# Scan of the state-space layer: the state update as eight scalar-tensor-tensor steps on VectorE, without the product on GpSimd

## The chip, the cores and the metric

The kernel runs on one core of one Trainium2 chip. The metric is the device time of one execution in microseconds; three executions of the kernel before gave 640.06 us as their median (634.88 to 642.98). One further execution was taken by the hardware profiler: it took 643.1 us, and its span from the first instruction to the last is 641.3 us. All rows below come from that one.

## The reference

The program is a small model of two layers on 2048 tokens (two sequences of 1024) of width 256. Layer 0 is an attention that acts on each token alone, then a mixture of eight experts. Layer 1 is a Mamba-2 style state-space layer, then a gated MLP with Hadamard-transformed weights. The change lies in the state-space layer, whose scan carries a state from chunk to chunk (the reference's chunks are 32 tokens long, the kernel's tiles 128, which is the same sum cut in other places):

```python
decay_chunk = jnp.exp(segsum(chunk_sums))
new_states = jnp.einsum('bhzc,bchpn->bzhpn', decay_chunk, states)
states_prev = new_states[:, :-1]
Y_off = jnp.einsum('bclhn,bchpn,bhcl->bclhp', Ch, states_prev, state_decay_out)
Y = (Y_diag + Y_off).reshape(b, l, h, p) + x * Dskip[None, None, :, None]
```

Written tile by tile, for each of 8 heads: state = state * (decay of this tile and head) + (what this tile adds). The decay is one number for a head and a tile; the state of a head is 128 x 64, of all heads 128 x 512.

## The kernel before

The scan walks over 16 tiles of 128 tokens. Tiles of the two sequences alternate, so that there are two states, `S0` and `S1`, and tile j works on state j mod 2 and so meets the state that tile j-2 left. Each of the five engines runs its own list of stages through the helper `scan_loop`: at step j an engine does each of its stages for tile j minus that stage's lag, in a written order. Steps 0 to 5 are written out, steps 6 to 11 run as a loop of two steps (three times round), the rest is written out again, with pieces of the next stage put beside it. Engines wait for each other by semaphores alone, so an engine's order is the program's.

Per tile k, in the names of the program:

- TensorE: `pe_segments` (L547, L548), `pe_diag` (L556, 8 products with `Mt` and `xdt` into bank 3), `pe_cb` of the next tile (L562, into bank 0), then `pe_state`: L566 multiplies the old state into bank 4, L571 forms from `xw` what the tile adds to the state, in bank 5. Transposing and projecting earlier tiles (L577, L408 to L410) stand in the same step. `pe_diag` of tile k+1 overwrites bank 3 and so waits until VectorE's L1015 has read it for tile k.
- VectorE: `dve_mix` makes `Mt` (L996, waits for L562), then `dve_sums`: L1008 (bank 4 times the out-decay), L1012 (the new state, from `Sd` and bank 5), L1015 (adds bank 3); then `dve_yT` (L1030), `dve_skip` (L1020, adds `xD`), `dve_gate` (L1026, times the gate `zs`).
- GpSimd: `pool_x` makes `xdt` (L788) and `xw` (L792) two steps ahead; `pool_rows` makes `Sd` (L803, the state times its decays) and `xD` (L804).
- ScalarE copies and exponentiates (L731, L737, L748, L752, L743); SyncE loads two short rows a tile.

In the last four steps VectorE's list gets extra work: L990 (output rows of the first tiles, both operands in SBUF), statistics of the next norm (L1540). When GpSimd has made its last `xD` (tile 15), SyncE loads the first weights of the MLP (L1266) into the room that the scan's buffers held. The last `xD` waits for L1020 of tile 13, since it uses the same buffer. ScalarE's next item, `w1_high` (L703), waits for that load, and behind it on ScalarE stand the copies of the last tiles.

The last two tiles of the walk leave no state (`carries` is false for them), so 14 tiles update one.

Of the kernel before, what the change touches and what calls it, by code (L numbers as in the profile page):

```python
# [5 lines left out]
ALU = mybir.AluOpType  # L6
# [28 lines left out]
DI, NH, HP, NS, CONV = 512, 8, 64, 128, 4  # L35
CONV_TILES = (DI + 2 * NS) // P
D_IN = 2 * DI + 2 * NS + NH
NB = 2
# [13 lines left out]
def build_program(nc, x, consts, wq, bq, wkv, bkv, gate_t, w_gu_t, w_down_t, sw_gu_t, sw_down_t, w_in, conv_w,  # L52
# [4 lines left out]
    with ExitStack() as ctx:  # L57
        def sem(name):
            return ctx.enter_context(nc.semaphore(name))

        def sb(name, shape, dt=F32, where=ctx):
            return where.enter_context(nc.sbuf_tensor(name, shape, dt))
# [27 lines left out]
        def region(allocate, size):  # L90

            with ExitStack() as r:
                base = nc.sbuf_base
                got = allocate(r)
                assert nc.sbuf_base - base <= size, (allocate.__name__, nc.sbuf_base - base, size)
            return got
# [103 lines left out]
        with ExitStack() as r:  # L200
# [11 lines left out]
            ex3 = sb("ex3", [P, 3, NT, NH], F32, r)  # L212
# [19 lines left out]
            xdt, xw, xD, Sd, S, ya, yg = region(state_region, 30000)  # L232
# [62 lines left out]
        s_xdt, s_xD, s_Sd, s_xw = sem("x_dt"), sem("x_D"), sem("state_decayed"), sem("x_weighted")  # L295
        s_yd, s_off, s_st, s_ya, s_S = sem("y_diag"), sem("y_off"), sem("state_add"), sem("y_sums"), sem("state")
# [81 lines left out]
        def need(eng, semaphore, value):  # L378

            if not isinstance(value, int) or value > 0:  # L380
                eng.wait_ge(semaphore, value)
# [21 lines left out]
        def bc(ap, shape):  # L403
            return ap.broadcast_to(shape)
# [30 lines left out]
        carries = lambda j: not isinstance(j, int) or j < NT - NB  # L435
# [169 lines left out]
        def tile_of(j, b):  # L605

            return b * (NT // NB) + (j // NB if isinstance(j, int) else (j - b) // NB)
# [146 lines left out]
        def mamba_pool(pool):  # L754
            g = nc.gpsimd
            pool.wait_ge(s_z, NT)
            pool.wait_ge(s_xbc, CONV_TILES * NC)
            pool.wait_ge(s_segc, 5)
            for b in range(NB):
                if b:  # L760
                    pool.wait_ge(s_segc, 5 + 3 * b)
                g.tensor_copy(RH[b][:], bc(head_of[:].rearrange("p (h o) -> p h o", o=1), [P, NH, P])).then_inc(s_segc, 1)
                g.memset(LH[b][:], 0.0).then_inc(s_segc, 1)
                pool.wait_ge(s_segc, 5 + 3 * b + 2)
                g.memset(LH[b][FLAT], 1.0).then_inc(s_segc, 1)
            pool.wait_ge(s_segc, 5 + 3 * NB)
            scan_loop(pool, ((0, pool_x), (1, pool_rows)))
# [9 lines left out]
        def pool_x(pool, j, b):  # L777
            g = nc.gpsimd
            one = bass.ds(tile_of(j, b), 1)
            rows = [P, NH, HP]  # L780
            per_head = lambda ap: bc(ap.rearrange("p o h -> p h o"), rows)
            x_rows = xs[:, one].rearrange("p o h d -> p (o h) d")
            if isinstance(j, int) and j == 0:
                pool.wait_ge(s_xs, NT)
                pool.wait_ge(s_silu, CONV_TILES * NC)
                pool.wait_ge(s_wst, 1)
            need(pool, s_yd, j - 1)
            g.tensor_tensor(xdt[b][:], x_rows, per_head(dts[:, 1, one, :]), ALU.mult).then_inc(s_xdt, 1)  # L788
            if not carries(j):
                return  # L790
            need(pool, s_st, j - 1)
            g.tensor_tensor(xw[b][:], x_rows, per_head(dts[:, 4, one, :]), ALU.mult).then_inc(s_xw, 1)  # L792

        def pool_rows(pool, j, b):
            g = nc.gpsimd
            one = bass.ds(tile_of(j, b), 1)
            rows = [P, NH, HP]
            per_head = lambda ap: bc(ap.rearrange("p o h -> p h o"), rows)
            x_rows = xs[:, one].rearrange("p o h d -> p (o h) d")
            need(pool, s_ya, 3 * (j - 1))  # L800
            if carries(j):
                pool.wait_ge(s_S, j + NB - 1)
                g.tensor_tensor(Sd[b][:], S[b][:], per_head(ex3[:, 2, one, :]), ALU.mult).then_inc(s_Sd, 1)  # L803
            g.tensor_tensor(xD[b][:], x_rows, bc(head_row[:, 1, :].rearrange("p (h o) -> p h o", o=1), rows), ALU.mult).then_inc(s_xD, 1)  # L804

        def combine(dve, t, k):
# [9 lines left out]
        def mamba_dve(dve):  # L816
# [124 lines left out]
            for b in range(NB):  # L941
                v.memset(S[b][:], 0.0).then_inc(s_S, 1)
            scan_loop(dve, ((1, dve_mix), (2, dve_sums), (3, dve_yT), (2, dve_skip), (2, dve_gate)),
                      {NT - 4: mlp_first_var, NT - 3: mlp_first_out, NT - 2: mlp_first_out2, NT - 1: mlp_first_stats, NT: mlp_first_moments, NT + 1: mlp_first_scale, NT + 2: mlp_first_low})

# [52 lines left out]
        def rows_y(b):  # L998
            return ya[b][:].rearrange("p (h d) -> p h d", d=HP)

        def dve_sums(dve, j, b):

            v = nc.vector
            one = bass.ds(tile_of(j, b), 1)
            bank3 = lambda i: banks[i][:].rearrange("p (h d) -> p h d", d=HP)
            dve.wait_ge(s_off, j + 1)
            need(dve, s_sq, j - 1)
            v.tensor_tensor(rows_y(b), bank3(4), bc(ex3[:, 0, one, :].rearrange("p o h -> p h o"), [P, NH, HP]), ALU.mult).then_inc(s_ya, 1)  # L1008
            if carries(j):
                dve.wait_ge(s_st, j + 1)  # L1010
                dve.wait_ge(s_Sd, j + 1)
                v.tensor_tensor(S[b][:], Sd[b][:], bank3(5), ALU.add).then_inc(s_S, 1)  # L1012
            dve.wait_ge(s_ya, 3 * j + 1)
            dve.wait_ge(s_yd, j + 1)
            v.tensor_tensor(rows_y(b), rows_y(b), bank3(3), ALU.add).then_inc(s_ya, 1)  # L1015
# [1090 lines left out]
```

## Time and profile before

| | |
|---|---|
| three executions, median (range) | 640.06 us (634.88 to 642.98) |
| profiled execution, its span | 643.1 us, 641.3 us |
| busy: TensorE, VectorE, ScalarE, GpSimd | 540.0, 444.8, 304.8, 178.6 us |
| state added on VectorE (L1012) | 14 times, 678 ns each |
| state times decay on GpSimd (L803) | 14 times, 1055 ns each |
| mean granted clock of TensorE | 0.928 |

The scan lies between about 375 and 490 us of the span. A timeline row is start, duration, engine, line and operation, result and operands, shape, and in brackets how long the engine had been idle and what ended that. Starts and durations of neighbouring VectorE instructions overlap a little (an instruction's record ends after the next one has begun), so a chain of them is read from start to start. PEld is TensorE's weight load; its row begins before that of the products.

### The profile page before, as it was taken

What the parts mean: (1) busy time and instruction counts of PE and PEld (TensorE: products, weight loads), DVE (VectorE), ACT (ScalarE), POOL (GpSimd) and SP (SyncE); (2) the same over time, 40 slices, a digit from 0 to 9 for tenths busy, and PEclk for the clock granted to TensorE, in tenths of its full rate; (3) what the DMA queues carried; (4) which work ended last, traced back from release to release, by engine and by line L of the source; (5) the groups of instructions that cost most, each with busy time, mean ns of one, the idle gap of its engine ahead of it and who ended that gap; (6) DMA issues with size and microseconds to landing.
All of it is one profiled execution on the core that took longest, in us unless ns stands there. A gap on an engine that the chain in (4) does not pass through costs nothing.

```text
span 641.3 us, 9647 instructions
## 1 busy us (share of the span) xinstructions
PE 540.0 (84%) x3062; PEld 444.7 (69%) x3071; DVE 444.8 (69%) x989; ACT 304.8 (48%) x647; POOL 178.6 (28%) x172
## 2 busy tenths in 40 slices
PE   1941684798889999879889869999995999999997
PEld 1840353687778787758678646777775867989897
DVE  5889999764555456696895939888995886465331
ACT  2472351354455443477776744455655545152320
POOL 0157321533342053152300057676720000000000
PEclk9985695998999999898898859999997999999999
DMA  8300620333333241120100000000051000000001
GB/s 302 107 23 33 147 69 1 93 104 85 98 110 95 82 158 35 31 66 9 58 1 1 2 9 2 3 2 2 4 150 49 0 1 0 32 4 1 33 1 66
DMA packets 24678, 33.14 MB, mean 52 GB/s; under 512 B 4944, under 2 KB 20144, under 8 KB 24640
## 3 DMA queue, kind: packets, MB, share of 16 engines
q1 hardware_dynamic: 15616, 18.24, 9.2%
q0 software_dynamic: 3408, 9.31, 5.4%
q10 hardware_dynamic: 5616, 5.11, 2.3%
q8 instruction: 21, 0.34, 0.2%
q14 instruction: 17, 0.14, 0.1%
HBM read 23.25 MB, written 9.40 MB: 51 GB/s over the span
## 4 chain that ended last, share of the span: by engine, by line
PE 63%; DVE 23%; ACT 6%; issue 5%; DMA 2%; SPq 0%; POOL 0%; POOLq 0%; ACTq 0%; DVEq 0%
PE bank L408 15%; PE bank L410 14%; PE bank L409 14%; PE bank L556 4%; DVE cv L836 3%; DVE xhat L1563 3%; DVE stats L1540 2%; PE bank L1990 2%; PE bank L1876 2%; PE bank L2016 2%; PE bank L566 2%; PE bank L571 2%; DVE X L813 1%; PE bank L2005 1%; DMA w_raw<-in_w_t 1%
## 5 line engine op out<-in xcount | busy, mean ns | idle before, releaser
L1876 PE MATMUL bank<-K,xhat 128*128 128x128 f32 x128 | 26.8, 343 | 50.9 <-DVE xhat L1563 50.9
L1330 POOL DMA_INDIRECT gx<-normed_rows,row_i x39 | 38.5, 988 | 81.4 <-PE bank L1990 55.5
L1876 PEld LDWEIGHTS bank<-K,xhat 128*128 128x128 f32 x128 | 18.2, 165 | 58.8 <-issue 47.1
L1338 POOL DMA_INDIRECT xs<-slots_out,slot_i x32 | 36.0, 1125 | 70.8 <-DVE X L813 41.2
L408 PE MATMUL bank<-xTh,w1h 128*128 128x512 f32 x128 | 51.9, 405 | 1.1 <-DVE xTl L1585 1.0
L410 PE MATMUL bank<-xTh,w1l 128*128 128x512 f32 x128 | 49.9, 390 | 0.0
L409 PE MATMUL bank<-xTl,w1h 128*128 128x512 f32 x128 | 49.9, 390 | 0.0
L836 DVE SCALAR_TENSOR_TENSOR cv<-xin,cw,cv 128x512 f32<-128x512 f32 x51 | 39.4, 776 | 11.2 <-ACT cv L619 11.0
L1142 DVE TENSOR_TENSOR stage<-stage,bank 128x512 f32<-128x512 f32 x32 | 22.0, 687 | 36.1 <-ACT stage L1099 35.9
L1099 ACT ACTIVATE stage<-bank 128x512 f32<-128x512 f32 x32 | 19.1, 598 | 58.3 <-PE bank L410 58.3
L408 PE MATMUL bank<-w2h,hh 128*128 128x256 f32 x128 | 36.5, 285 | 0.7 <-DVE w2l L1138 0.7
L408 PE MATMUL bank<-guh,gxh 128*128 x78 | 29.1, 373 | 9.3 <-DVE gxl L1821 9.2
L409 PE MATMUL bank<-w2l,hh 128*128 128x256 f32 x128 | 36.2, 283 | 0.0
L410 PE MATMUL bank<-w2h,hl 128*128 128x256 f32 x128 | 36.2, 283 | 0.0
L556 PEld LDWEIGHTS bank<-xdt,Mt 128*128 128x128 f32 x256 | 32.4, 201 | 5.1 <-issue 3.3
L556 PE MATMUL bank<-xdt,Mt 128*128 128x64 f32 x256 | 32.2, 281 | 1.8 <-DVE ya L1015 1.8
L1563 DVE TENSOR_SCALAR xhat<-X,mv,rstd 128x256 f32<-128x256 f32 x64 | 30.4, 534 | 0.5
L1371 ACT ACTIVATE xTh<-bank 128x512 fp32r<-128x512 f32 x32 | 17.8, 599 | 26.7 <-PE bank L1876 26.7
L408 PEld LDWEIGHTS bank<-xTh,w1h 128*128 128x128 f32 x128 | 24.0, 188 | 7.7 <-DVE xTl L1585 1.2
L1481 ACT ACTIVATE e_act<-bank 128x176 f32<-128x176 f32 x39 | 12.4, 318 | 34.8 <-PE bank L410 34.8
L996 DVE TENSOR_TENSOR Mt<-Em,bank 128x1024 f32<-128x1024 f32 x16 | 19.5, 1218 | 12.7 <-PE bank L562 9.9
L409 PEld LDWEIGHTS bank<-xTl,w1h 128*128 128x128 f32 x128 | 24.0, 188 | 5.7 <-issue 1.0
(309 smaller groups left out, 1780.7 us busy)
## 6 DMA issues: line engine op xcount, KB each, us to landing
slots_out<-yo ACTq DMA_DIRECT2D x39, 128.0 KB, 1.7
gul<-in_w_gu_t SPq DMA_DIRECT2D x4, 704.0 KB, 8.8
X<-in_x SPq DMA_DIRECT2D x4, 512.0 KB, 6.4
normed_rows<-xhat SPq DMA_DIRECT2D x4, 512.0 KB, 4.6
w_raw<-in_w_t SPq DMA_DIRECT2D x4, 512.0 KB, 7.5
out<-X SPq DMA_DIRECT2D x4, 512.0 KB, 2.9
stage<-in_w_in SPq DMA_DIRECT2D x2, 644.0 KB, 5.0
d1l<-in_w_down_t SPq DMA_DIRECT2D x2, 512.0 KB, 5.9
```

The lines of the kernel that those rows point to most:

```text
L408: nc.tensor.matmul(o, ah, bh, start=first, stop=False)
L409: nc.tensor.matmul(o, ah, bl, start=False, stop=False)
L410: return nc.tensor.matmul(o, al, bh, start=False, stop=last)
L556: last = nc.tensor.matmul(banks[3][:, h * HP:(h + 1) * HP], Mt[b][:, h, :], xdt[b][:, h, :], start=True, stop=True)
L836: v.scalar_tensor_tensor(cv[slot(n)][:], xin[slot(n)][:, k:k + CH], cw[:, m, k:k + 1], cv[slot(n)][:], ALU.mult, ALU.add).then_inc(s_conv, 1)
L996: nc.vector.tensor_tensor(Mt[b][:], Em[:], bc(banks[0][:, 0:P].rearrange("p (o l) -> p o l", o=1), [P, NH, P]), ALU.mult).then_inc(s_Mt, 1)
L1099: a(h_act[n % 3][:], banks[n % 2][:], ACT.Silu).then_inc(s_hact, 1)
L1142: v.tensor_tensor(h_act[n % 3][:], h_act[n % 3][:], banks[2 + n % 2][:], ALU.mult).then_inc(s_hm, 1)
L1330: g.indirect_dma_start(gx[j % 4][:], None, xn_dram, bass.IndirectOffsetOnAxis(row_i[:, j:j + 1], 0)).then_inc(s_gx[j % 4], 16)
L1338: g.indirect_dma_start(got[t % 4][:, k, :], None, ys_dram, bass.IndirectOffsetOnAxis(slot_i[:, k, t:t + 1], 0)).then_inc(s_got[t % 4], 16)
L1563: nc.vector.tensor_scalar(xhat[:, t, :], X[:, t, :], mv[:, t, 0:1], rstd[:, t:t + 1], ALU.subtract, ALU.mult).then_inc(s_xhat, 1)
L1876: last = nc.tensor.transpose(norm_bank(n, k)[:, i * P:(i + 1) * P], xhat[:, c * TPC + i, k * P:(k + 1) * P], ident)
```

## The change

The product on GpSimd goes. On VectorE the one addition over 128 x 512 becomes eight instructions over 128 x 64, one for each head, each of which multiplies the state by that head's decay (a column of `ex3`, one number for each partition) and adds the part of bank 5, in place in `S`. The wait for `Sd` goes with it. On GpSimd the wait for the sums that stood in `pool_rows` now stands in `pool_x` ahead of `xw`, for tiles that carry a state, and for one tile later than before in the step: at step j it was L1020 of tile j-3, it is now L1020 of tile j-2.

```diff
@@ pool_x
             need(pool, s_st, j - 1)
+            need(pool, s_ya, 3 * (j - 1))
             g.tensor_tensor(xw[b][:], x_rows, per_head(dts[:, 4, one, :]), ALU.mult).then_inc(s_xw, 1)
@@ pool_rows
-            need(pool, s_ya, 3 * (j - 1))
-            if carries(j):
-                pool.wait_ge(s_S, j + NB - 1)
-                g.tensor_tensor(Sd[b][:], S[b][:], per_head(ex3[:, 2, one, :]), ALU.mult).then_inc(s_Sd, 1)
+            if not carries(j):
+                need(pool, s_ya, 3 * (j - 1))
             g.tensor_tensor(xD[b][:], x_rows, bc(head_row[:, 1, :].rearrange("p (h o) -> p h o", o=1), rows), ALU.mult).then_inc(s_xD, 1)
@@ dve_sums
                 dve.wait_ge(s_st, j + 1)
-                dve.wait_ge(s_Sd, j + 1)
-                v.tensor_tensor(S[b][:], Sd[b][:], bank3(5), ALU.add).then_inc(s_S, 1)
+                for h in range(NH):
+                    last = v.scalar_tensor_tensor(S[b][:, h, :], S[b][:, h, :], ex3[:, 2, one, h:h + 1].rearrange("p o h -> p (o h)"), bank3(5)[:, h, :],
+                                                  ALU.mult, ALU.add)
+                last.then_inc(s_S, 1)
```

VectorE's list, one step written out behind the loop, before (`ex` is `ex3`; the names are result and operands):

```order
L1008 TENSOR_TENSOR ya<-bank,ex 128x512
L1012 TENSOR_TENSOR S<-Sd,bank 128x512
L1015 TENSOR_TENSOR ya<-ya,bank 128x512
L1030 TENSOR_TENSOR yTl<-bank,yTh 128x512
L1020 TENSOR_TENSOR ya<-ya,xD 128x512
L1026 TENSOR_TENSOR yg<-ya,zs 128x512
```

and now:

```order
L1007 TENSOR_TENSOR ya<-bank,ex 128x512
L1011 SCALAR_TENSOR_TENSOR S<-S,ex,bank 128x64 x8
L1016 TENSOR_TENSOR ya<-ya,bank 128x512
L1031 TENSOR_TENSOR yTl<-bank,yTh 128x512
L1021 TENSOR_TENSOR ya<-ya,xD 128x512
L1027 TENSOR_TENSOR yg<-ya,zs 128x512
```

Eight short instructions stand ahead of the addition of bank 3 (L1015 before, L1016 now). Inside the loop of steps 6 to 11 each of the eight has a register instruction (`L1011 ISA`) ahead of it, which sets the place of its decay; L1012 had none.

GpSimd's list, one step written out behind the loop, with what each waits for, before:

```order
L788 TENSOR_TENSOR xdt<-xs,dts 128x512 [waits y_diag]
L792 TENSOR_TENSOR xw<-xs,dts 128x512 [waits state_add]
L803 TENSOR_TENSOR Sd<-S,ex 128x512 [waits state,y_sums]
L804 TENSOR_TENSOR xD<-xs,head_row 128x512
```

and now:

```order
L788 TENSOR_TENSOR xdt<-xs,dts 128x512 [waits y_diag]
L793 TENSOR_TENSOR xw<-xs,dts 128x512 [waits y_sums,state_add]
L803 TENSOR_TENSOR xD<-xs,head_row 128x512
```

`Sd` is gone, and the wait for VectorE's sums (`y_sums`) stands one instruction earlier, ahead of `xw`.

## Rows read from the trace of the kernel before

**Rows 1.** The page, chain that ended last: shares of the span by engine.
```profile
PE 63%; DVE 23%; ACT 6%; issue 5%; DMA 2%; SPq 0%; POOL 0%; POOLq 0%; ACTq 0%; DVEq 0%
```

**Rows 2.** Stretches of the scan: busy us (instructions) by engine, granted clock, DMA.
```profile
394.00:454.00 60.00, 59.72 (x392) 47.15 (x395) 53.31 (x67) 30.55 (x85) 41.94 (x38) 1.00 0.01 3
454.00:482.00 28.00, 26.82 (x177) 21.09 (x177) 26.15 (x43) 15.48 (x36) 11.44 (x10) 1.00 0.35 101
```

**Rows 3.** Timeline of one tile inside the loop: TensorE, VectorE and GpSimd.
```profile
432.28 1.97 PEld L556 LDWEIGHTS bank<-xdt,Mt 128*128 128x128 f32 x16
...
434.86 1.22 DVE L996 TENSOR_TENSOR Mt<-Em,bank 128x1024 f32<-128x1024 f32 x1 [0.72 <-PE bank L562]
...
435.36 1.02 PE L571 MATMUL bank<-xw,cur 128*128 128x512 f32 x2
...
436.57 1.04 POOL L792 TENSOR_TENSOR xw<-xs,dts 128x512 f32 x1 [0.81 <-PE bank L571]
436.60 0.68 DVE L1012 TENSOR_TENSOR S<-Sd,bank 128x512 f32<-128x512 f32 x1
...
437.19 0.68 DVE L1015 TENSOR_TENSOR ya<-ya,bank 128x512 f32<-128x512 f32 x1
...
437.57 1.04 POOL L803 TENSOR_TENSOR Sd<-S,ex 128x512 f32<-128x512 f32 x1
...
438.39 0.77 DVE L1020 TENSOR_TENSOR ya<-ya,xD 128x512 f32<-128x512 f32 x1
...
438.57 1.49 POOL L804 TENSOR_TENSOR xD<-xs,head_row 128x512 f32<-128x512 f32 x1
...
438.74 1.97 PEld L556 LDWEIGHTS bank<-xdt,Mt 128*128 128x128 f32 x16
...
439.31 1.30 DVE L1026 TENSOR_TENSOR yg<-ya,zs 128x512 f32<-128x512 f32 x1
```

**Rows 4.** Instructions of line L556: who kept them waiting (us, times).
```profile
  DVE ya L1015: 1.8, 3
```

**Rows 5.** Timeline at the start of the scan: L1015 of tile 0, L556 of tile 1.
```profile
387.06 0.68 DVE L1015 TENSOR_TENSOR ya<-ya,bank 128x512 f32<-128x512 f32 x1
...
387.86 1.86 PEld L556 LDWEIGHTS bank<-xdt,Mt 128*128 128x128 f32 x16 [1.07 <-issue]
```

**Rows 6.** Timeline of VectorE: short instructions followed directly by another.
```profile
119.14 0.20 DVE L1827 TENSOR_TENSOR eg<-e_act,bank 128x48 f32<-128x48 f32 x1
119.25 0.33 DVE L1828 TENSOR_TENSOR eg<-e_act,bank 128x176 f32<-128x176 f32 x1
...
299.69 0.48 DVE L813 SCALAR_TENSOR_TENSOR X<-xs,gates,X 128x256 f32<-128x256 f32 x1
300.08 0.75 DVE L836 SCALAR_TENSOR_TENSOR cv<-xin,cw,cv 128x512 f32<-128x512 f32 x1
```

**Rows 7.** Instructions of line L1026: the register instruction ahead of it, in ns.
```profile
L1026 DVEq FUSED_REGOPS  x6: 65/65/71, 413.3 to 445.7; - x6
```

**Rows 8.** Timeline of the scan's last steps: VectorE, GpSimd, ScalarE.
```profile
454.16 1.22 DVE L996 TENSOR_TENSOR Mt<-Em,bank 128x1024 f32<-128x1024 f32 x1 [0.64 <-issue]
...
458.49 1.41 DVE L1026 TENSOR_TENSOR yg<-ya,zs 128x512 f32<-128x512 f32 x1
...
460.03 1.67 DVE L990 SCALAR_TENSOR_TENSOR X<-xhat,rms,X 128x256 f32<-128x256 f32 x2
...
471.59 0.68 DVE L1020 TENSOR_TENSOR ya<-ya,xD 128x512 f32<-128x512 f32 x1
472.30 0.69 DVE L1026 TENSOR_TENSOR yg<-ya,zs 128x512 f32<-128x512 f32 x1
...
472.35 1.55 POOL L804 TENSOR_TENSOR xD<-xs,head_row 128x512 f32<-128x512 f32 x1 [3.30 <-DVE ya L1020]
...
482.47 2.00 ACT L703 ACTIVATE w1h<-w_raw 128x1024 fp32r<-128x1024 f32 x2 [3.06 <-DMA w_raw<-in_w_t]
```

**Rows 9.** Chain of waits at the end of the scan: start, duration, what.
```profile
474.42 8.03 DMA w_raw<-in_w_t
```

## The prediction, made before the changed kernel ran

> **What bounds the scan now.** I read the chain of waits first: TensorE holds 63% of it, VectorE 23% [rows 1]. Then the stretches: from 394 to 454 us TensorE is busy 59.72 of 60 us, VectorE 53.31, GpSimd 41.94; from 454 to 482 us VectorE is busy 26.15 of 28 [rows 2]. So the scan has a middle in which TensorE never stops, and an end in which VectorE hardly does. A change that lengthens VectorE's list and shortens GpSimd's must be priced in each stretch by itself.
>
> The timeline of one tile says how much room VectorE has in the middle [rows 3]. From one L556 to the next (432.28 to 438.74) a tile takes 6.46 us, and that is TensorE's own work. Beside it runs a ring through VectorE: L556 starts, L562 follows, and `Mt` starts 2.58 us later (434.86); the state update starts 1.74 us after that (436.60); it holds VectorE for 0.59 us, until L1015 starts (437.19); L1015 lasts 0.68 us; and L556 of the next tile may start 0.12 us after L1015 ends (387.74 to 387.86 at the start of the scan, where it did wait) [rows 5]. With U for the time of the state update, the ring is 2.58 + 1.74 + U + 0.68 + 0.12 = 5.12 + U. With U = 0.59 it is 5.71 us, 0.75 us inside TensorE's 6.46. **U may grow to 1.34 us before the middle pays anything.**
>
> **What one head costs.** No row before has the new instruction (128 x 64, one operand in PSUM, one scalar per partition). What counts is the step from one start to the next. Below: a 128 x 48 instruction with an operand in PSUM and no scalar per partition has its successor 0.11 us later (119.14 to 119.25) [rows 6]; 16 more elements at 0.6 us for 512 add about 0.02, so 0.13 for 64. Above: a scalar-tensor-tensor with such a scalar over 128 x 256 has its successor 0.39 us after its start (299.69 to 300.08) and lasts 0.48 [rows 6]. An element costs 1.05 ns (L996 over 1024 lasts 1.22 us, L1012 over 512 lasts 0.68) [rows 3]: the 48 wide ones leave 0.06 us of fixed cost in 0.11 us (0.112 - 0.050), the 256 wide ones 0.12 us in 0.39 (0.39 - 0.267). So the scalar seems to cost 0.06 us more, and one head is 0.067 + 0.12 = 0.19 us from start to start; its whole duration would be 0.48 - 0.20 = 0.28. I take 0.19, because L813 is the same operation with the same kind of scalar; the ends are 0.13 and 0.28. **U = 8 x 0.19 = 1.52 us, 0.93 more than now.** Inside the loop each head also has a register instruction ahead of it, of the kind that takes 65 ns ahead of L1026 [rows 7]; VectorE's queue can issue it while the head before runs 0.19 us, so I price it at nothing; if it were not covered, a head would be 0.26.
>
> The Trainium skill, VectorE: DVE Perf Modes, "The TRN2 errata", says that a part of the cost that does not depend on size falls due for every instruction, and advises tiles of at least 512 elements: a rule against this change. By its 58 cycles for operands in SBUF a head would be (58 + 64) / 0.96 GHz = 0.127 us, as an estimate, and the sum that of rival A below. The 48 wide row agrees with those 58 cycles, the 256 wide one with a scalar shows twice as much.
>
> **The change part by part.**
> *Product on GpSimd removed.* 14 products of 1.04 us in the rows (437.57) [rows 3]. Nobody waited for them: VectorE starts L1012 directly behind its predecessor. On the path they cost nothing, but they set where `xD` falls.
> *The wait moved ahead of `xw`.* `xw` started 0.19 us after L571 (436.38 to 436.57) [rows 3]; it now starts after L1020 of the same tile, about 2.5 us later (438.39 + 0.77 against 436.57). Behind it on GpSimd stand `xD` and `xdt`; the three together are 3.1 us of 6.46. L571 of two tiles on uses `xw`, so nobody comes to wait. Cost: nothing.
> *Lock between VectorE and GpSimd.* L1026 multiplies two SBUF tensors. It takes 1.30 us beside an `xD` of 1.49 (439.31 against 438.57) [rows 3], and 0.69 us where it started first, ahead of an `xD` that then needed 1.55 (472.30 against 472.35) [rows 8]. In these rows one waits for the whole of the other, and the first to start goes first. The Trainium skill, SBUF — State Buffer, "SBUF: two separate sides", calls the pair of ports that the two engines share an exclusive lock; these rows agree. Now GpSimd is released by L1020's end, as in that last row, and L1026 starts 0.03 us after L1020's end outside the loop against GpSimd's 0.08 [rows 8]; inside, 0.15 (439.16 to 439.31) against GpSimd's 0.19 after L571 [rows 3]. So L1026 should go first and be 0.69 everywhere, 0.6 us less a tile.
>
> **The sum**, against the profiled execution of 643.1 us (3.0 us above the median of the three):
> 1. Start. L556 waits for L1015 three times in the whole scan [rows 4], twice at its start. There each update is on the path: 2 x 0.93, less 0.1 for the shorter L1026: +1.8 us.
> 2. Middle, 9 tiles: the ring becomes 5.12 + 1.52 = 6.64, 0.18 above TensorE's 6.46: +1.6 us.
> 3. End. From 454.16 VectorE does not wait until the last L1020 that matters (tile 13, 471.59) [rows 8]. Three updates: +2.8. L1026 at 458.49 falls from 1.41 to 0.69, L1020 by 0.08: -0.8. Two L990 took 1.67 us beside GpSimd's work; alone they would be 0.39 + 0.48 = 0.87, and if both `xw` and `xD` now get ahead of them 2.8: I take +0.2, bounds -0.8 and +1.1. Together +2.2 us.
> 4. Behind it nothing absorbs this: L1020 of tile 13 releases the last `xD`, that the load of the MLP's weights (8.03 us) [rows 9], and ScalarE stands still 3.06 us for that load [rows 8].
>
> Sum: 1.8 + 1.6 + 2.2 = +5.6 us; on the median 640.06 + 5.6 = **645.7 us**, 0.9% slower. A change under 2% (12.8 us) is within what a measurement of this kernel tells from nothing; the three runs alone span 8 us.
>
> **Rivals.**
> *A. Eight heads cost hardly more than one update (not slower).* If the scalar is free, a head is 0.13, U = 1.04, inside 1.34: the middle pays nothing, the start 2 x 0.45 - 0.1 = 0.8, the end 3 x 0.45 - 0.8 - 0.8 = -0.3 with free L990. +0.5: **640.6 us**. For it: the 48 wide row. Against it: the 256 wide row with a scalar.
> *B. GpSimd wins the lock inside the loop.* The margin there is 0.04 us. Then L1026 waits until `xw` ends, 0.19 + 1.04 us after L1020's end, and VectorE's own list rules: 1.74 + 1.52 + 1.20 (L1015 to L1020) + 0.69 + 1.23 + 0.69 = 7.07 a tile, 0.43 more for 6 tiles: +2.6, **648.3 us**. For it: the thin margin. Against it: all starts point the other way.
> *C. Each head waits for the end of the one before (slower).* Then a head is 0.28, U = 2.24 and VectorE's ring is the bound: 7.36 a tile, +0.90 for 9 tiles = 8.1; start 2 x 1.65 - 0.1 = 3.2; end 3 x 1.65 - 0.6 = 4.4. +15.7: **655.8 us**, 2.4%. It decides from U = 1.34 on, and passes 2% at about U = 2.0. With the register instructions uncovered (0.26 in 6 tiles) it comes to about +9. For it: the scalar and the registers are new to this place. Against it: every VectorE row with a direct successor begins before its predecessor's record ends [rows 6].
> *D. A gain over 2%* would need the end of the scan to come 13 us earlier; TensorE's own 6.46 us a tile stand against that.
>
> **How the numbers follow.** Forecast (U about 1.5, lock won) 0.55; A 0.17; B 0.13; C with its partial form 0.13; D 0.02. The forecast alone lies between 642 and 650. The range takes in A and most of C, with the spread of the runs: 639 to 654. Over 2% slower is the full form of C and a little of B on a bad day: 0.11. Faster by 2%: 0.02. Within: 0.87.
>
> **What would show it.** The eight L1011 should start 0.19 us apart and fill 1.5 us; L1016 should be what L556 waits for in the middle, at 6.6 us a tile; L1027 should fall to 0.69 us and `xw` beside it rise to about 1.5; the load of the weights should start about 5.6 us later. Heads 0.13 apart make A right, 0.28 make C right, an L1027 above 1.3 us in the loop makes B right. Wrong altogether would be a scan of the same length with heads 0.19 apart, or a difference that lies outside the scan.

## The result and the profile after

The changed kernel took 643.50 us in the median of 20 executions (637.58 to 648.38), the kernel before, run beside it, 640.17 us (634.88 to 645.62). The ratio is **1.0077, with 95% between 1.0052 and 1.0102**: slower by 0.5 to 1.0%, which is 3.3 to 6.5 us. The ratio leaves out executions that count as slow; of all twenty the medians lie 3.3 us apart (0.5%) and the means 2.0. The forecast was 645.7 us and +5.6 us. The total came near. Two of its terms did not: the middle of the scan cost almost nothing, and behind the scan some 3 us came back that the prediction took as lost. That the total is near all the same is partly luck, as the account below shows.

The profiled execution took 643.64 us, its span is 641.4. The page's busy times and its chain by engine, beside [rows 1]:

```profile
PE 541.3 (84%) x3062; PEld 442.0 (69%) x3071; DVE 449.5 (70%) x1087; ACT 304.6 (47%) x647; POOL 166.7 (26%) x158
PE 62%; DVE 24%; ACT 6%; issue 5%; DMA 1%; SPq 0%; ACTq 0%; DVEq 0%
```

VectorE has 4.7 us more work than before, GpSimd 11.9 less, and one point of the chain has gone from TensorE to VectorE. The two stretches, columns as in [rows 2] (the scan begins 3.5 us earlier in this execution, so the same stretch of the span lies 3.5 us later in the scan):

```profile
394.00:454.00 60.00, 59.48 (x388) 46.43 (x392) 54.46 (x130) 29.88 (x83) 32.14 (x28) 1.00 0.01 3
454.00:482.00 28.00, 25.04 (x164) 19.26 (x164) 27.79 (x59) 15.91 (x37) 11.76 (x10) 1.00 0.24 76
```

In the middle TensorE stands still 0.5 us of 60 (0.3 before); at the end VectorE is busy 27.79 of 28 us. The new instructions, and those of the gate's product (L1026 before, L1027 now): durations in ns as least/median/most, first and last start.

```profile
L1011 DVE SCALAR_TENSOR_TENSOR S<-S,ex,bank x112: 265/273/281, 383.8 to 473.7; 128x64 f32<-128x64 f32 x112
L1011 DVEq FUSED_REGOPS  x48: 57/57/72, 411.2 to 444.5; - x48
L1027 DVE TENSOR_TENSOR yg<-ya,zs x16: 691/692/694, 386.8 to 486.6; 128x512 f32<-128x512 f32 x16
```

The gate's product takes 0.69 us in all 16 tiles; before, it took 1.30 beside `xD` [rows 3]. One tile in the loop, beside [rows 3]:

```profile
432.26 0.68 DVE L1016 TENSOR_TENSOR ya<-ya,bank 128x512 f32<-128x512 f32 x1
432.99 1.91 PEld L556 LDWEIGHTS bank<-xdt,Mt 128*128 128x128 f32 x16 [0.18 <-DVE ya L1016]
434.28 0.69 DVE L1027 TENSOR_TENSOR yg<-ya,zs 128x512 f32<-128x512 f32 x1
434.32 1.55 POOL L793 TENSOR_TENSOR xw<-xs,dts 128x512 f32 x1 [2.86 <-DVE ya L1021]
435.52 1.22 DVE L995 TENSOR_TENSOR Mt<-Em,bank 128x1024 f32<-128x1024 f32 x1 [0.54 <-PE bank L562]
437.25 1.61 DVE L1011 SCALAR_TENSOR_TENSOR S<-S,ex,bank 128x64 f32<-128x64 f32 x8
438.79 0.68 DVE L1016 TENSOR_TENSOR ya<-ya,bank 128x512 f32<-128x512 f32 x1
```

The eight steps last 1.61 us as a group and L1016 starts 1.54 us after the first of them: **U = 1.54 us**, or 0.193 from head to head. The register instructions of 57 ns ahead of each do not show in it. L1027 starts 0.04 us ahead of `xw` and goes first; `xw` takes 1.55 us in place of 1.04. Who kept L556 waiting in the whole scan, beside [rows 4]:

```profile
  issue: 8.1, 9
  DVE ya L1016: 6.1, 11
```

Three waits of 1.8 us became eleven of 6.1. The ring does bind TensorE in the middle, but it costs almost nothing there, as the following ledger shows.

**The ledger.** A single execution's span cannot be laid beside another's: the first `Mt` of the scan starts at 378.05 us before, at 374.54 in the changed kernel and at 377.01 in a second execution of it, so the stages ahead of the scan scatter by some us. I therefore count from that first `Mt`. Each column is the difference of two row starts, in us: to L556 of tile 2; from there to L556 of tile 11 (nine tiles); to the addition of `xD` of tile 13; from the first issue of the load of the first MLP weights to ScalarE's first use of them (L703); and from the first `Mt` to the MLP's first product.

| kernel | start | middle | end | load | first Mt to MLP |
|---|---|---|---|---|---|
| before | 15.53 | 58.10 | 19.91 | 8.48 | 116.30 |
| before_again | 15.45 | 58.09 | 19.91 | 8.07 | 115.80 |
| changed | 19.67 | 58.21 | 22.64 | 5.32 | 119.96 |
| after_again | 17.10 | 58.22 | 23.11 | 5.35 | 116.48 |
| wait_only | 15.25 | 58.10 | 19.99 | 5.33 | 112.44 |
| heads_old_wait | 16.99 | 58.22 | 21.83 | 5.33 | 116.57 |
| one_step | 15.35 | 58.09 | 19.05 | 5.53 | 111.32 |
| half_heads | 19.21 | 68.61 | 26.31 | 5.32 | 133.36 |
| first_copied | 16.17 | 58.21 | 22.64 | 5.32 | 116.52 |
| before_load_first | 16.40 | 58.10 | 19.92 | 5.35 | 112.50 |
| load_first | 16.97 | 58.22 | 23.29 | 5.41 | 116.62 |
| before_load_later | 13.65 | 58.10 | 19.91 | 8.38 | 114.38 |
| before_load_after_last_mt | 15.40 | 58.09 | 19.91 | 5.51 | 114.72 |
| wait_load_first | 16.18 | 58.10 | 19.99 | 5.46 | 112.44 |

Two stretches have no column: 2.4 us from that addition to the first issue, and from L703 to the MLP's first product (11.88 us before, 11.73 in the changed kernel, 10.29 in after_again). From the MLP's first product to the end of the span it is 146.9 us in all of them, to within 0.1: nothing behind that product differs. The changed kernel against the kernel before, in the first profiles: start +4.1, middle +0.1, end +2.7, load -3.2, the stretch behind it -0.2; together +3.66 (116.30 to 119.96).

### The profile page after: what moved, and what is told of

It is laid out like the page before. It is cut to its first block, busy times and chain, and to the rows that moved or that the text cites. A ratio compares the mean times of both kernels' runs of the same rounds, so it can differ in the third digit from the quotient of the medians.

```text
span 641.4 us, 9753 instructions
## 1 busy us (share of the span) xinstructions
PE 541.3 (84%) x3062; PEld 442.0 (69%) x3071; DVE 449.5 (70%) x1087; ACT 304.6 (47%) x647; POOL 166.7 (26%) x158
## 4 chain that ended last, share of the span: by engine, by line
PE 62%; DVE 24%; ACT 6%; issue 5%; DMA 1%; SPq 0%; ACTq 0%; DVEq 0%
PE bank L408 15%; PE bank L410 14%; PE bank L409 14%; PE bank L556 4%; DVE cv L835 3%; DVE xhat L1564 3%; DVE stats L1541 2%; PE bank L1877 2%; PE bank L1991 2%; PE bank L2017 2%; PE bank L566 2%; PE bank L571 2%; DVE X L812 1%; PE bank L2006 1%; PE bank L548 1%
## 5 line engine op out<-in xcount | busy, mean ns | idle before, releaser
L556 PEld LDWEIGHTS bank<-xdt,Mt 128*128 128x128 f32 x256 | 31.8, 200 | 9.7 <-issue 8.1
L556 PE MATMUL bank<-xdt,Mt 128*128 128x64 f32 x256 | 32.4, 282 | 4.9 <-DVE ya L1016 4.9
L793 POOL TENSOR_TENSOR xw<-xs,dts 128x512 f32<-128x512 f32 (+1 forms) x14 | 20.3, 1449 | 40.6 <-DVE ya L1021 40.6
```

Of the source, the lines that this page charges most:

```text
L556: last = nc.tensor.matmul(banks[3][:, h * HP:(h + 1) * HP], Mt[b][:, h, :], xdt[b][:, h, :], start=True, stop=True)
```

## The experiments

**before_again and after_again**: both kernels as they are, one profile each.

> The kernel before, profiled a second time, to see which of its numbers stay. In the first profile the MLP's first weights took 8.03 us from the first issue to the wake of ScalarE, against at most 5.3 us in the changed kernel, and TensorE's clock rose during L571 of tile 0. Theory (load): the 8.03 belongs to this order of the loads, since the 1 MB load of wv, issued 4.5 us earlier, is still moving; it is 7.5 to 8.5 again. Rival (chance): the load's time varies by itself and may be 5 to 6. Theory (clock): L556 of tile 2 starts 15.5 us after the first Mt, within 0.5. Rival: the clock's rise moves by some us from run to run, and with it this number, by 1 to 3 us.

> The changed kernel, profiled a second time. First profile: L556 of tile 2 starts 19.7 us after the first Mt (before: 15.5), 2.3 us more than the sum of the two longer state updates allows, because TensorE ran at the lower of its two levels until tile 1's L571; load of the first MLP weights at most 5.3 us. Theory (systematic): both numbers stay, within 0.5 us, because the longer update leaves TensorE idle longer at the start. Rival (chance): the 2.3 us are the luck of one execution, and this one shows 17.0 to 17.6.

They give the ledger a second row of each. Middle, end and load repeat within 0.5 us. The sum of the changed kernel does not (119.96 and 116.48): 1.4 us of that lie behind ScalarE's first use of the weights, where the granted clock stays at 1.00 in after_again and is 0.64 from 486 to 490 us in the first profile, and 2.6 at the start. The 0.5 by which the end differs (22.64 and 23.11) goes with a granted clock of 0.75 from 467 to 472 us in after_again, where the first profile has 1.00. The start is 17.10 here and 19.67 in the first profile. The two differ in TensorE's granted clock; first the first profile, then after_again (columns as in [rows 2]; the clock is the third number from the right):

```profile
385.00:390.00 5.00, 4.01 (x21) 2.87 (x21) 3.64 (x7) 1.09 (x2) 3.10 (x3) 0.82 0.01 4
390.00:395.00 5.00, 3.85 (x17) 2.08 (x17) 3.82 (x12) 2.88 (x8) 0.39 (x1) 0.84 0.01 2
```

```profile
385.00:390.00 5.00, 3.46 (x24) 2.60 (x23) 3.77 (x12) 1.79 (x5) 1.57 (x2) 1.00 0.01 2
390.00:395.00 5.00, 3.77 (x19) 2.13 (x19) 4.96 (x13) 2.89 (x8) 1.91 (x2) 1.00 0.02 4
```

At the start of the scan TensorE comes from the lower level, 1.2 GHz (0.50 and 0.52 from 380 to 385 us in the first profiles of the two kernels, busy 5.00 of 5 us in both). In after_again it is at the upper one, 2.4 GHz, from 385 us on; in the first profile it is below that for part of the next ten. The kernels with one addition show such a spread too, 13.65 to 16.40. The upper level is reached about 3.5, 7.3 or 10.3 us after the first `Mt`, and executions can be compared where that moment is the same. Tile 0 is from its L556 to the next one; "one instruction" takes in the runs below in which tiles 0 and 1 have no eight steps:

| upper level from | tile 0, one instruction | tile 0, eight steps | start, one instruction | start, eight steps |
|---|---|---|---|---|
| 3.5 us | 6.66 | 7.59, 7.60 | 13.65 | 16.97, 16.99 |
| 7.3 us | 8.33 to 8.46 | 9.32 | 15.25 to 15.53 | 17.10 |
| 10.3 us | 9.32, 9.33 | 10.26 | 16.17 to 16.40 | 19.67 |

So tile 0 pays 0.9 us for the eight steps whenever the clock rises. Tile 1 takes 5.50 to 5.73 us with one instruction and 6.44 in after_again; in the three other executions with eight steps it takes 8.04 to 8.06, because the clock falls to the lower level again during it. Ahead of that fall TensorE stood still 0.99 to 1.62 us for L1016. One of the three is heads_old_wait: L556 of tile 1 with its wait, and the stretch behind it (the clock as above); then the same L556 in after_again:

```profile
381.46 2.43 PE L556 MATMUL bank<-xdt,Mt 128*128 128x64 f32 x16 [1.62 <-DVE ya L1016]
382.00:385.00 3.00, 3.00 (x16) 2.55 (x16) 1.22 (x3) 0.00 (x0) 1.04 (x1) 0.63 0.00 0
```

```profile
387.70 1.97 PE L556 MATMUL bank<-xdt,Mt 128*128 128x64 f32 x16 [1.54 <-DVE ya L1016]
```

after_again stood still for 1.54 us and its clock stayed, so why it falls in three of four is open; with one instruction TensorE stands still 0.7 us at most there, and the clock falls in none of nine. The start thus costs 1.6 us where the clock stays and 3.3 where it falls again. The +4.1 of the first pair is such a 3.3 and a clock that rose later.

**wait_only and heads_old_wait**: the two halves of the change apart. wait_only keeps the product on GpSimd and the one addition; heads_old_wait has the eight steps, and GpSimd waits ahead of `xw` for the sums of a tile earlier, which are long done.

```diff
 wait_only, against the kernel before
@@ pool_x
+            need(pool, s_ya, 3 * (j - 1))
@@ pool_rows
-            need(pool, s_ya, 3 * (j - 1))
+            if not carries(j):
+                need(pool, s_ya, 3 * (j - 1))
 heads_old_wait, against the changed kernel
@@ pool_x
-            need(pool, s_ya, 3 * (j - 1))
+            need(pool, s_ya, 3 * (j - 2))
@@ pool_rows
-            if not carries(j):
+            if isinstance(j, int) and j >= NT - NB - 1:
                 need(pool, s_ya, 3 * (j - 1))
```

> One part of the change alone: the wait for L1020 moved ahead of xw; the product Sd stays on GpSimd and VectorE adds once. Theory: GpSimd's work falls behind L1026, so L1026 takes 0.69 us everywhere (it was 1.30 in the loop), as in the changed kernel; U stays 0.59. The middle stays at 6.46 us a tile because TensorE sets it; the end gains up to 0.8 us from L1026 and loses up to 1.5 us where xw gets ahead of L950 and L990. Ratio to before 0.997 to 1.003. Rival: the lock is what the changed kernel paid for; then this one is slower by 0.5% or more, like the change.

> The other part alone: eight heads on VectorE, no Sd, but the wait ahead of xw is for L1020 one tile earlier, so that xw starts at L571 as before and xD directly behind it. Theory: xD is done before L1021 begins, so there is no lock in the middle either (L1027 0.69 us); the start pays as in the changed kernel; in the last steps xw no longer gets ahead of L949 and L989 (0.85 and 0.6 us). Expected 0.5 to 1.5 us faster than the changed kernel, ratio to before 1.004 to 1.007. Rival: the eight heads need GpSimd kept away from them by the moved wait; then the eight heads together take more than 1.7 us where xdt or xw runs beside them, and this is slower than the changed kernel.

wait_only: 636.64 us, ratio 0.9973 (0.9936 to 1.0009). heads_old_wait: 642.79 us, ratio 1.0092 (1.0054 to 1.0131). The slowdown belongs to the eight steps; the moved wait by itself costs no time that can be told from none. heads_old_wait was expected at 1.004 to 1.007, 0.5 to 1.5 us faster than the changed kernel. Its ratio lies above that, its median among all executions (642.79 against 639.30) within; its end is 0.8 us shorter, but its time is not shown to be lower. The gate's product in wait_only, and then in heads_old_wait:

```profile
L1028 DVE TENSOR_TENSOR yg<-ya,zs x16: 691/692/693, 385.3 to 479.8; 128x512 f32<-128x512 f32 x16
```

```profile
L1027 DVE TENSOR_TENSOR yg<-ya,zs x16: 691/692/695, 382.1 to 481.1; 128x512 f32<-128x512 f32 x16
```

So moving the wait is enough to get 0.69 us everywhere, and so is dropping the product on GpSimd, with the eight steps in its place. In the middle this is worth nothing, since TensorE sets the time there (58.10 with it and without). At the end the two differ. The kernel before, the changed kernel (three rows) and heads_old_wait (two rows), VectorE and GpSimd:

```profile
453.36 0.16 DVE L950 TENSOR_SCALAR rms<-ssq 128x4 f32<-128x4 f32 x1
```

```profile
453.65 1.48 POOL L793 TENSOR_TENSOR xw<-xs,dts 128x512 f32<-128x512 f32 x1 [2.83 <-DVE ya L1021]
454.14 1.01 DVE L949 TENSOR_SCALAR rms<-ssq 128x4 f32<-128x4 f32 x1
...
461.05 2.24 DVE L989 SCALAR_TENSOR_TENSOR X<-xhat,rms,X 128x256 f32<-128x256 f32 x2
```

```profile
449.42 0.16 DVE L949 TENSOR_SCALAR rms<-ssq 128x4 f32<-128x4 f32 x1
456.09 1.67 DVE L989 SCALAR_TENSOR_TENSOR X<-xhat,rms,X 128x256 f32<-128x256 f32 x2
```

With the moved wait `xw` starts behind L1021, just ahead of two instructions of VectorE whose operands all lie in SBUF. L949, over 128 x 4, then takes 1.01 us instead of 0.16 and the pair of L989 2.24 instead of 1.67. L949 ends as `xw` does (455.15 and 455.13). That it is tiny does not spare it; the exclusive lock that the Trainium skill describes (SBUF — State Buffer, "SBUF: two separate sides") is borne out by these rows. It is 0.8 us of the end: 22.64 against 21.83.

**one_step and half_heads**: the cost of a step.

```diff
 one_step
-                for h in range(NH):
-                    last = v.scalar_tensor_tensor(S[b][:, h, :], S[b][:, h, :], ex3[:, 2, one, h:h + 1]...
+                flat = S[b][:].rearrange("p h d -> p (h d)")
+                v.scalar_tensor_tensor(flat, flat, ex3[:, 2, one, 0:1].rearrange("p o h -> p (o h)"), banks[5][:],
+                                       ALU.mult, ALU.add).then_inc(s_S, 1)
 half_heads
                 for h in range(NH):
+                    for half_ in (slice(0, HP // 2), slice(HP // 2, HP)):
+                        last = v.scalar_tensor_tensor(S[b][:, h, half_], S[b][:, h, half_], ...
```

> Left out: the decay by head; one scalar-tensor-tensor over 128 x 512 takes the first head's decay for all eight, so there is one instruction a tile in place of eight and everything else stands as in the changed kernel. Theory (the cost is the part of each short instruction that does not depend on its size): the update falls from 1.54 to 0.66 us; from the first Mt to the third L556 it is 15.3 us instead of 17.0, from L556 of tile 11 to the addition of xD of tile 13 20.3 instead of 22.9, and the time is 0.994 of the changed kernel, that is 0.997 to 1.003 of the kernel before. Rival (the cost comes from the update in place, which reads S while GpSimd is elsewhere in the step, or from the lost product on GpSimd): 17.0 and 22.9 stay and the time is 1.008 of the kernel before.

> Sixteen steps of 32 columns in place of eight of 64. Theory (a step of 0.193 us is 0.067 for its 64 columns and 0.126 that does not depend on size): a step is 0.16 us, the update 2.5 us, the ring of the middle 6.47 + 1.0 = 7.4 us a tile; nine such tiles give +8.5, start and end +2 and +3, so 13 us more than the changed kernel, 1.027 to 1.031 of the kernel before. Rival 1 (the register instruction of 57 ns ahead of each step shows once a step is short): 0.22 us a step inside the loop, 3.5 us an update there, 6 us more, 1.037. Rival 2 (steps cost by their columns): the update stays at 1.6 us and the time at 1.008.

one_step: 638.16 us, ratio 0.9959 (0.9927 to 0.9992). half_heads: 661.04 us, ratio 1.0303 (1.0259 to 1.0347), inside what the theory gave. VectorE in a tile of one_step, then of half_heads:

```profile
430.33 0.74 DVE L1011 SCALAR_TENSOR_TENSOR S<-S,ex,bank 128x512 f32<-128x512 f32 x1
430.98 0.68 DVE L1015 TENSOR_TENSOR ya<-ya,bank 128x512 f32<-128x512 f32 x1
```

```profile
435.25 2.61 DVE L1012 SCALAR_TENSOR_TENSOR S<-S,ex,bank 128x32 f32<-128x32 f32 x16
437.78 0.68 DVE L1017 TENSOR_TENSOR ya<-ya,bank 128x512 f32<-128x512 f32 x1
```

From start to start a step takes 0.65 us for 512 columns, 0.193 for 64 and 2.53 / 16 = 0.158 for 32. Between 64 and 512 a column costs 1.02 ns (0.457 / 448), so 0.193 - 0.065 = **0.128 us of a 64 wide step does not depend on its size**; from 32 to 64 it comes out at 0.123. The prediction had 0.12, from one row of another stage. Multiplying and adding in place is not what costs: in one instruction it takes 0.06 us more than the addition before (0.65 against 0.59). That most of a short instruction is a fixed part is also what the Trainium skill warns of (VectorE: DVE Perf Modes, "The TRN2 errata"); by its table the part goes by the place of the operands, 58 cycles in SBUF and 120 in PSUM, as an estimate 0.06 and 0.125 us. The rows here agree with both figures but not with that split: L1011 reads bank 5 in PSUM and has 0.128, L813 has 0.12 with its operands in SBUF [rows 6], and L1012 of the kernel before, which reads bank 5 too, but without a scalar, has 0.59 - 512 x 1.02 ns = 0.07.

half_heads also shows where the room ends. Its steps in the middle, apart from one of 9.05 us at a lower clock, are 7.42 to 7.48 us a tile: U grew by 0.99 us against the changed kernel, the tile from 6.47 by 0.97. At U = 1.54 the ring was already at its limit, with nothing to spare. Two numbers of one_step missed: its end is 19.05, where 20.3 was expected, and its time lies just below the 0.997 to 1.003.

**first_copied**: tiles 0 and 1, whose old state is zero, copy bank 5 into the state.

```diff
+                if isinstance(j, int) and j < NB:
+                    v.tensor_copy(S[b][:], bank3(5)).then_inc(s_S, 1)
+                else:
...
```

> The first two tiles copy bank 5 into the state, which is zero until then, in one instruction; the other tiles keep the eight steps. Theory (the start of the scan pays 0.9 us for each of its two updates, as the forecast's first term has it): from the first Mt to the third L556 15.4 us instead of 17.0, the rest as in the changed kernel, 1.5 us less than it in all, 1.005 of the kernel before. Rival (TensorE's work of earlier tiles fills the start, the 1.6 us were the clock's): 17.0 stays and the time is 1.008.

640.96 us, ratio 0.9990 (0.9958 to 1.0023); the start 16.17, not 15.4. Tile 1 answers as expected: from its L556 to that of tile 2 it is 5.50 us, 6.44 in after_again, 5.72 before. So does tile 0 beside an execution whose clock rose as late: 9.32 us, 10.26 in the first profile of the changed kernel. That the start is 16.17 and not 15.4 is that late clock. Bank 5 came late here, with TensorE at the lower level:

```profile
384.38 0.69 DVE L1011 COPY S<-bank 128x512 f32<-128x512 f32 x1 [1.02 <-PE bank L571]
385.78 1.86 PEld L556 LDWEIGHTS bank<-xdt,Mt 128*128 128x128 f32 x16 [0.64 <-issue]
```

before_load_first, with one addition and as late a clock, has the same 9.32. The time fell from 1.0077 to 0.9990 of the kernel before, 5.6 us, give or take 2.6 by the two intervals, or 2.9 by the medians of all executions (643.50 - 640.17 against 640.96 - 640.50). The ledger has 3.4 against the first profile (119.96 and 116.52), and nothing against after_again, whose clock rose earlier and did not fall again. So the times put most of the slowdown on the eight steps of the first two tiles; by how much is not known better than this.

**before_load_first, load_first, wait_load_first**: the load of the last MLP weights (`wv`) is issued behind the four loads of the first ones (`w_raw`).

```diff
-            sp.wait_ge(s_cur, 3 * NT)
-            sp.dma_start(wv[0][:], w2_t.rearrange("(j p) d -> p j d", p=P)).then_inc(s_w2ld, 16)
...
                     sp.dma_start(w1_raw[:, :, g, cols], w.rearrange("(k p) n -> p k n", p=P)[:, :, cols]).then_inc(s_w1ld[side], 16)
+            sp.wait_ge(s_cur, 3 * NT)
+            sp.dma_start(wv[0][:], w2_t.rearrange("(j p) d -> p j d", p=P)).then_inc(s_w2ld, 16)
```

> The kernel before with one edit: the load of the MLP's last weights (wv), which is issued 4.5 us ahead of the first ones (w_raw), is issued behind them. Theory 1 (the two loads share the DMA engines, and that makes the first weights take 8 us from issue to use): 5.3 us from the first issue to ScalarE's first use, the MLP begins 2.7 us sooner, 0.996 of the kernel before. Theory 2 (the transfer is slow for another reason): 8 us stay, 1.000.

> The changed kernel with the load of the last MLP weights issued behind that of the first, as in the run on the kernel before. Theory (the changed kernel already has its first weights in 5.3 us, and so has nothing to win there): 5.3 us stay, the time stays 1.004 to 1.008 of the kernel before, and the distance to the kernel before with the same edit (0.9955) shows the whole cost of the eight steps, 5.6 to 7 us. Rival (the order of the loads helps any kernel): 3 us less than the changed kernel, 1.003 or below.

> A candidate that may beat both kernels: the one addition over 128 x 512 and GpSimd's product stay, GpSimd's wait moves ahead of xw as in the change, and the load of the last MLP weights is issued behind that of the first. Theory (the two gains are the same 3 us of the load): from the first Mt to the MLP's first product 111 to 112.5 us, as with either edit alone, 0.994 to 0.997 of the kernel before. Rival (the gains add, since the moved wait also shortens the gate's product from 1.3 to 0.69 us): 109 to 110 us, 0.990.

before_load_first: 636.92 us, ratio **0.9955 (0.9921 to 0.9990)**, the load 5.35 us in place of 8.48. Another 1.6 us of its ledger lie behind ScalarE's first use (10.30 against 11.88 us), where the granted clock stays at 1.00 in it and in the two other runs with this edit. load_first: 643.84 us, ratio 1.0058 (1.0022 to 1.0093), the load 5.41 as in the changed kernel. Once both have the short load they stand 1.0% apart, 0.0103 x 640 = 6.6 us, give or take 3 by the two intervals; by the ledger 4.1 (116.62 and 112.50), in which the start has only 0.6 because the clock rose at 3.5 us in one and at 10.3 in the other; with a start of 1.6 or 3.3 it would be 5.2 or 6.9, as an estimate. That is what the change costs when no load pays it back. wait_load_first: 639.47 us, ratio 1.0003 (0.9968 to 1.0037). Its ledger is that of either edit alone (112.44), so the gains do not add, as its theory said; but its time was not below that of the kernel before, where 0.994 to 0.997 was expected. No version here is shown to be better than before_load_first.

**before_load_later and before_load_after_last_mt**: the same load, with `wv` still ahead, issued later.

```diff
             sp.wait_ge(s_xD, NT)
+            sp.wait_ge(s_Mt, NT - 1)
 and
             sp.wait_ge(s_xD, NT)
+            sp.wait_ge(s_Mt, NT)
```

> The kernel before with one edit: SyncE's four loads of the first MLP weights (w_raw) also wait for the Mt of tile 14, so they are issued about 1.5 us later. Theory 1 (the 8 us from issue to use come from a meeting in the first microsecond after the issue, where the end of the wv transfer, two instruction fetches and an issue item of 1.2 us lie together): 5.3 us from issue to use, so ScalarE's first use comes about 1 us sooner although the load starts later, and the time is 0.995 to 1.000 of the kernel before. Theory 2 (the load of this program is slow wherever it starts): 8 us stay, ScalarE's use comes 1.5 us later, 1.002.

> The edit of the run before_load_later, whose wait turned out to be met already when SyncE came to it, with a wait that is met later: SyncE's four loads of the first MLP weights wait for the Mt of the last tile, so they are issued about 1.5 us later than in the kernel before. Theory 1 (the 8 us from issue to use come from the meeting with the end of the wv transfer and the instruction fetches in the first microsecond): 5.3 us from issue to use, ScalarE's first use about 1 us sooner although the load starts later, 0.995 to 1.000 of the kernel before. Theory 2 (the load of the kernel before is slow wherever it starts): 8 us stay, the use comes 1.5 us later, 1.002.

The first was a miss of mine: the wait was met already, SyncE issued no later than before, and the load took 8.38 us again (ratio 0.9976, 0.9939 to 1.0012). The second delays the issue by 1.4 us (97.34 us after the first `Mt`, 95.94 before): 638.10 us, ratio 0.9952 (0.9920 to 0.9984). SyncE's issue of the load and ScalarE's first use of it, and the GB/s in 40 slices of the 9 us from the issue on; this kernel first, then SyncE and the slices of the kernel before (its L703 is in [rows 8]):

```profile
472.37 1.92 SPq L1267 DMA_DIRECT2D w_raw<-in_w_t  x4
477.88 2.00 ACT L703 ACTIVATE w1h<-w_raw 128x1024 fp32r<-128x1024 f32 x2 [1.62 <-DMA w_raw<-in_w_t]
GB/s 0 0 0 0 73 27 91 291 346 264 137 264 291 364 410 391 391 419 410 373 328 355 273 246 309 291 364 355 419 428 428 382 328 209 64 0 0 0 0 0
```

```profile
473.99 2.69 SPq L1266 DMA_DIRECT2D w_raw<-in_w_t  x4
GB/s 378 64 5 0 82 55 46 200 273 328 400 428 273 218 118 155 200 218 200 291 209 173 228 137 209 164 200 273 200 309 364 337 401 401 391 373 373 319 264 128
```

The load that starts 1.4 us later is used 5.51 us after its issue instead of 8.48, and ends 1.1 to 1.6 us sooner (102.85 after the first `Mt`, 104.42 and 103.92 in the two executions of the kernel before). So the 8 us did not belong to the program but to the moment. In the kernel before the last bytes of `wv` (the 378 GB/s of the first slice) and two instruction fetches fall into the first microsecond. Its DMA queues in that microsecond, with packets, MB and share of 16 engines:

```profile
q1 hardware_dynamic: 89, 0.08, 22.2%
q8 instruction: 1, 0.02, 7.1%
q14 instruction: 1, 0.01, 2.2%
```

SyncE needs 2.69 us for its four issues instead of 1.92, and between about 2.7 and 6.3 us behind the issue the load runs at about half its rate. wait_only starts its load under the last bytes of `wv` as well and with one of the two fetches, and has 5.33; the overlap with `wv` alone is therefore not the cause. Of the fourteen executions in the ledger the three slow ones are those in which the larger fetch (q8) starts within the first microsecond, and the same three have slow issues, 2.45 to 2.69 us against 1.92 to 1.95 in the other eleven. The two always came together, so which of them it is, or whether one makes the other, is open.

## Why the prediction was near, and where it failed

**The price of a head**: 0.19 us predicted, 0.193 measured; U 1.52 and 1.54. The nearest row, a scalar-tensor-tensor of another stage with the same kind of scalar [rows 6], gave it. Rival A (0.13) and the full rival C (0.28) fall on this row.

**The register instructions** priced at nothing: right, U in the loop is eight steps of 0.193.

**The lock**: L1027 goes first and takes 0.69 us in every tile, `xw` 1.55 beside it; rival B falls. The reason given, the moved wait, is only one of two that suffice: dropping the product does it too (heads_old_wait).

**Start**, +1.8: it is 1.6 where the clock stays, 0.9 in tile 0 and 0.7 in tile 1, and the waits named are there. That the longer standstill can be followed by a fall of TensorE's clock, which makes it 3.3 (three of four executions), was not seen.

**Middle**, +1.6: it was +0.1, and this is a term that was mis-sized. The ring was put at 6.64 us a tile; the tile above has 432.99 to 435.52, 435.52 to 437.25, 1.54, 0.68 and 0.05, which is 2.53 + 1.73 + 1.54 + 0.68 + 0.05 = 6.53, the tile ahead of it 6.41, and the mean of nine is 6.47, as much as TensorE's own 6.46. Two pieces were too long: L556 to `Mt` was read where L556's row began behind work of TensorE that was still running, 2.58 against 2.53 and 2.37 where L556 waits, and the handoff of 0.12 came from the start of the scan where it is 0.05 here. An error of 0.17 us in the ring, times nine tiles, was the whole term. The room was not 0.75 us of growth but about 0.94, which the eight steps fill.

**End**, +2.2: it was +2.7, and +3.2 where the clock fell. Updates and the gate's product, put at +2.0, are +1.9 where the wait is the old one (heads_old_wait, 21.83 against 19.91). The share for `xw` ahead of L990 was taken as +0.2 with +1.1 as its bound; it is 0.8, and it took L949 too, which the prediction did not look at.

**"Behind it nothing absorbs this"**: this step failed. The load took 5.32 us instead of 8.48, and ScalarE no longer stands still for it; now VectorE's variance is what it waits for:

```profile
482.67 0.20 ACT L1367 ACTIVATE std<-var 128x4 f32<-128x4 f32 x1 [0.69 <-DVE var L1551]
482.78 2.00 ACT L703 ACTIVATE w1h<-w_raw 128x1024 fp32r<-128x1024 f32 x2
```

The prediction carried the 8.03 us of [rows 9] over as a fixed length. It was the length at one moment: issued 1.4 us later, the same load took 5.51.

**The sum.** By the ledger the start is +1.6 or, where the clock falls again, +3.3, the middle +0.1, the end +2.7 to +3.2 and the load -2.7 to -3.2: about +1.7 or +3.4 together; the first profiles have +3.66. The prediction's +5.6 was 1.5 too high by the middle and about 3 too high by the load, and 0.5 to 1 too low at the end and up to 1.5 at the start. The timing, 3.3 to 6.5 us by the ratio and 3.3 by the medians of all executions, lies above +1.7 and takes in +3.4. The ledger has one or two profiles of a kernel and the timing many executions, and how often the clock falls again in those was not measured. Between nothing (3.3 against +3.4) and 3.2 us (the ratio's 4.9 against +1.7) of the measured difference is therefore not accounted for. So the forecast has the price of a step right and two terms wrong, and that its total lies near the ratio's 4.9 is partly luck: by the ledger it is 2 to 4 us too high.

## What to carry to other kernels

Splitting one wide VectorE instruction into n short ones costs (n - 1) fixed parts, here 0.128 us each with a scalar per partition; take the price from a row with the same operation and the same kind of operand. When a ring has a room of less than a microsecond, add it up from rows of a place where it binds or quote its error, since a tenth of a microsecond times the tiles is the answer. And a transfer's time in one profile holds for its moment only: before carrying it over, look at what it overlaps, and try an issue one or two microseconds later or behind its neighbour.

## What the runs showed of the hardware

- A load of four times 512 KB was in use 8.07 to 8.48 us after its issue at one moment and 5.3 to 5.5 us at others, and the one that was issued 1.4 us later finished first.
- A VectorE instruction over 128 x 4 with both operands in SBUF took 1.01 us instead of 0.16 beside a GpSimd product of 1.48.
- At the start of the scan the clock's rise from 1.2 to 2.4 GHz came 3.5, 7.3 or 10.3 us after the first `Mt`, which alone moves the start from 13.65 to 16.40 us with one addition, more than the 1.6 us that the change costs there where the clock stays. In three of four executions with eight steps it fell again, and tile 1 took 8.04 to 8.06 us instead of 6.44.
- The part of a VectorE instruction that does not depend on its size was 0.12 to 0.13 us with a scalar per partition, with an operand in PSUM (L1011) and without one (L813), and 0.07 for an addition without such a scalar that reads PSUM (L1012).
